# Graph attention on one core: logits of a block in one VectorE operation, and the slope product in PSUM

**Profiler page.** One profiled execution on the slowest core, in us unless ns is written; L12 is line 12 of the kernel. 1 busy time (PEld: TensorE's weight loads), 2 busy tenths in 40 slices (PEclk: granted clock), 3 DMA queues, 4 the chain that ended last, 5 costly groups with the idle time before them and its releaser, 6 DMA issues. The chain is left out here.

```text
span 2021.1 us, 19964 instructions
## 1 busy us (share of the span) xinstructions
PE 1541.9 (76%) x6828; PEld 630.6 (31%) x6828; DVE 1538.3 (76%) x1527; ACT 1180.6 (58%) x1276; POOL 200.8 (10%) x108
## 2 busy tenths in 40 slices
PE   3995757786658887677878878837946969999985
PEld 2662422332232223222222222213432333333332
DVE  5336628898848999899999999963198958888873
ACT  2663446665339996688988889820105944444432
POOL 0000047677400000000000000000000000000000
PEclk9997978999979998899999999977968979999997
DMA  7203512222212220444444344410003425555531
GB/s 285 73 1 142 213 42 58 63 69 66 81 66 87 100 84 22 146 133 148 167 155 157 126 156 161 132 63 8 0 1 140 168 78 177 168 169 168 172 115 42
DMA packets 74331, 222.46 MB, mean 110 GB/s; under 512 B 10019, under 2 KB 14254, under 8 KB 70382
## 3 DMA queue, kind: packets, MB, share of 16 engines
q1 hardware_dynamic: 74230, 221.18, 32.4%
HBM read 184.26 MB, written 36.90 MB: 109 GB/s over the span
## 5 line engine op out<-in xcount | busy, mean ns | idle before, releaser
L1351 ACT ACTIVATE l_E<-l_ps 128x1024 f32<-128x1024 f32 x256 | 252.7, 1012 | 31.7 <-PE l_ps L1300 31.3
L1345 ACT ACTIVATE l_ps<-l_X,l_ad 128x1024 f32<-128x1024 f32 x171 | 191.2, 1118 | 36.4 <-DVE l_X L1372 25.7
L873 DVE TENSOR_TENSOR_SCAN l_hs<-l_dA,l_state,l_dBu 128x512 f32<-128x512 f32 x128 | 156.9, 1268 | 54.3 <-POOL l_dBu L617 38.9
L1902 PE MATMUL l_acc<-l_W,l_hW 128*128 128x512 f32 x384 | 186.0, 607 | 12.6 <-DVE l_W L2042 6.1
L1311 PE MATMUL l_acc<-l_E,l_V 128*32 128x512 f32 x1024 | 140.9, 623 | 64.3 <-ACT l_E L1351 42.7
L1297 PE MATMUL l_ps<-l_rows,ident_b 128*128 128x512 bf16 x512 | 158.9, 393 | 39.0 <-DMA l_BT<-adj_masks 24.2
L1991 ACT ACTIVATE l_U<-l_ps,l_e 128x1024 f32<-128x1024 f32 x96 | 106.7, 1112 | 136.9 <-PE l_ps L1891 136.9
L1143 ACT ACTIVATE l_t<-l_masked,l_ad 128x1024 bf16<-128x1024 f32 x180 | 180.9, 1257 | 0.0
L2042 DVE TENSOR_TENSOR l_W<-l_U,adjT 128x1024 f32<-128x1024 f32 x96 | 117.4, 1223 | 60.3 <-ACT l_U L1991 59.8
L1372 DVE SCALAR_TENSOR_TENSOR l_X<-adjT,w_L_eW,l_AS 128x1024 f32<-128x1024 f32 x128 | 157.2, 1278 | 5.2 <-DMA l_AS<-l_as_rows 4.7
L1372 DVE SCALAR_TENSOR_TENSOR l_X<-adjT,w_L_eW,x_nat 128x1024 f32<-128x1024 f32 x128 | 157.4, 1279 | 0.3 <-ACT l_ps L1345 0.3
(11 more groups left out here) (332 smaller groups left out, 2496.9 us busy)
## 6 DMA issues: line engine op xcount, KB each, us to landing
l_BT<-adj_masks SPq DMA_DIRECT2D x128, 512.0 KB, 3.3
l_mk<-l_masks SPq DMA_DIRECT2D x96, 512.0 KB, 3.6
adjT<-in_adjT SPq DMA_DIRECT2D x16, 1024.0 KB, 5.8
l_bc<-l_b_rows SPq DMA_DIRECT2D x64, 256.0 KB, 3.1
adj_bf<-l_adj_b SPq DMA_DIRECT2D x32, 256.0 KB, 2.0
adj_masks<-l_mask SPq DMA_DIRECT2D x16, 512.0 KB, 2.9
l_masks<-l_neg SPq DMA_DIRECT2D x16, 512.0 KB, 2.9
l_masks<-l_BT SPq DMA_DIRECT2D x16, 512.0 KB, 3.7
```

The costliest lines, as they stand in the source:

```text
L873: v.tensor_tensor_scan(hs[:, g % HR, cb, :], dA[:, (CB * g + cb) % AR, :], dBu[:, g % 2, cb, :], state[:, g % DS, cb:cb + 1], ALU.mult, AL ...
L1345: act.activation(ps[:, g % PR, :, :].rearrange("p q c -> p (q c)"), X[:, g % XR, :], ACT.Prelu, bias=ad[:, jb, h:h + 1], alpha=0.2).then_i ...
L1351: act.activation(E[:, g % ER, :], ps[:, g % PR, :, :].rearrange("p q c -> p (q c)"), ACT.Exp).then_inc(s_e, 1)
L1902: mm = pe.matmul(acc[:, q, :], hW[:, jb, :], W[:, g % 2, ds(q * CH, CH)], start=jb == 0, stop=jb == NB - 1, skip_group_check=True)
```

**Timings so far.**

- Time, median of 3 runs: 2023.8 us (2022.13 to 2029.81)
- The profiled execution's own time: 2022.88 us
- Its span in the profile: 2021.1 us
- VectorE (DVE) busy over the span: 1538.3 us, 76%
- ScalarE (ACT) busy over the span: 1180.6 us, 58%
- TensorE (PE) busy over the span: 1541.9 us, 76%
- Stage of the change: from 829.8 to about 1326 us of the span

**Task.**

```python
# H = 8 heads, D = 16, ALPHA = 0.2, n = 2048
h = (x @ W.T).reshape(n, H, D)
a_src = jnp.einsum('nhd,hd->nh', h, attn_src)
a_dst = jnp.einsum('nhd,hd->nh', h, attn_dst)
attn = a_src[:, None, :] + a_dst[None, :, :]
attn = attn + adj_matrix[:, :, None] * edge_W[:, 0] + edge_b
mask = (adj_matrix > 0)[:, :, None]
attn = jnp.where(mask, attn, -jnp.inf)
attn = jnp.where(attn >= 0, attn, ALPHA * attn)
attn = jax.nn.softmax(attn, axis=1)
h_out = jnp.einsum('ijh,jhd->ihd', attn, h).reshape(n, H * D)
...
```

**Patch.** The logits of both units of a block become one operation of 2048 columns, and `X` becomes a ring of two whole blocks in place of three units. VectorE's product with 0.2 is written into the unit's slot of `ps`, where the maximum reads it and overwrites it; `Y` is gone, and the wait for the slot stands ahead of the product. VectorE's list now holds the logits one block ahead of the leaky operations.

```diff
@@ -1230,12 +1230,11 @@
 
     with ExitStack() as ctx:
         LEAKY_ON_VECTOR = (0, 0, 1)
-        PR, XR, ER, BR = 3, 3, 3, 2
+        PR, XR, ER, BR = 3, 2, 3, 2
         NU = H2 * UNITS
         AS0 = k.sb(ctx, "l2_AS", [P, N])
         AS = (AS0[:, :], k.x[:, :, :].rearrange("p b f -> p (b f)"))
-        X = k.sb(ctx, "l2_X", [P, XR, HALF])
-        Y = k.sb(ctx, "l2_Y", [P, HALF])
+        X = k.sb(ctx, "l2_X", [P, XR, N])
         E = k.sb(ctx, "l2_E", [P, ER, HALF])
         BT = k.sb(ctx, "l2_BT", [P, BR, N], BF16)
         sums = k.sb(ctx, "l2_sums", [P, CH])
@@ -1270,7 +1269,7 @@
                 for G in range(H2 * NB):
                     h, jb = divmod(G, NB)
                     if jb == 8 and 1 <= h < H2 - 1:
-                        sp.wait_ge(s_x, UNITS * h)
+                        sp.wait_ge(s_x, NB * h)
                         sp.wait_ge(s_as[(h + 1) % 2], 16 * ((h + 1) // 2))
                         sp.dma_start(AS[(h + 1) % 2], as_rows[h + 1].partition_broadcast(P)).then_inc(s_as[(h + 1) % 2], 16)
                     if G >= BR:
@@ -1339,10 +1338,10 @@
                     h, jb, half = of(g)
                     if on_vector[g]:
                         return
-                    act.wait_ge(s_x, g + 1)
+                    act.wait_ge(s_x, g // 2 + 1)
                     if g >= PR:
                         act.wait_ge(s_e, g - PR + 1)
-                    act.activation(ps[:, g % PR, :, :].rearrange("p q c -> p (q c)"), X[:, g % XR, :], ACT.Prelu, bias=ad[:, jb, h:h + 1], alpha=0.2).then_inc(s_la, 1)
+                    act.activation(ps[:, g % PR, :, :].rearrange("p q c -> p (q c)"), X[:, g // 2 % XR, ds(half * HALF, HALF)], ACT.Prelu, bias=ad[:, jb, h:h + 1], alpha=0.2).then_inc(s_la, 1)
 
                 def exps(g):
                     act.wait_ge(s_add, g + 1)
@@ -1361,28 +1360,27 @@
             def _(v):
                 v.wait_ge(s_z, 1)
 
-                def logits(g):
-                    h, jb, half = of(g)
-                    if g % UNITS == 0:
+                def logits(G):
+                    h, jb = divmod(G, NB)
+                    if jb == 0:
                         v.wait_ge(s_as[h % 2], 16 * (h // 2 + 1))
-                    if g == 2 * (NB - 2):
+                    if G == NB - 2:
                         v.wait_ge(k.s_again, 16)
-                    if g >= XR:
-                        wait_leaky(v, g - XR)
-                    v.scalar_tensor_tensor(X[:, g % XR, :], k.adj_rows(jb, half * HALF, HALF), w["L2_eW"][:, h:h + 1], AS[h % 2][:, ds(half * HALF, HALF)],
-                                           ALU.mult, ALU.add).then_inc(s_x, 1)
+                    if G >= XR:
+                        for half in range(2):
+                            wait_leaky(v, 2 * (G - XR) + half)
+                    v.scalar_tensor_tensor(X[:, G % XR, :], k.adj_rows(jb), w["L2_eW"][:, h:h + 1], AS[h % 2], ALU.mult, ALU.add).then_inc(s_x, 1)
 
                 def leaky(g):
                     h, jb, half = of(g)
                     n = vec_before[g]
-                    v.wait_ge(s_x, g + 1)
-                    if n:
-                        v.wait_ge(s_lv, n)
-                    v.tensor_scalar(Y[:, :], X[:, g % XR, :], ad[:, jb, h:h + 1], 0.2, ALU.add, ALU.mult).then_inc(s_sl, 1)
-                    v.wait_ge(s_sl, n + 1)
+                    x, out = X[:, g // 2 % XR, ds(half * HALF, HALF)], ps[:, g % PR, :, :].rearrange("p q c -> p (q c)")
+                    v.wait_ge(s_x, g // 2 + 1)
                     if g >= PR:
                         v.wait_ge(s_e, g - PR + 1)
-                    v.scalar_tensor_tensor(ps[:, g % PR, :, :].rearrange("p q c -> p (q c)"), X[:, g % XR, :], ad[:, jb, h:h + 1], Y[:, :], ALU.add, ALU.max).then_inc(s_lv, 1)
+                    v.tensor_scalar(out, x, ad[:, jb, h:h + 1], 0.2, ALU.add, ALU.mult).then_inc(s_sl, 1)
+                    v.wait_ge(s_sl, n + 1)
+                    v.scalar_tensor_tensor(out, x, ad[:, jb, h:h + 1], out, ALU.add, ALU.max).then_inc(s_lv, 1)
 
                 def copy_sums(h):
                     v.wait_ge(s_pv, NB * (h + 1))
@@ -1401,16 +1399,16 @@
                     v.tensor_tensor(hout[:, :, ds(h * HD, HD)].rearrange("p (c b) d -> p c b d", b=4), av[:, :, :, 0:HD],
                                     rv.unsqueeze(3).broadcast_to([P, 4, 4, HD]), ALU.mult).then_inc(s_ho, 1)
 
+                logits(0)
                 for g in range(NU):
-                    logits(g)
-                    if g >= 1 and on_vector[g - 1]:
-                        leaky(g - 1)
+                    if g % 2 == 0 and g + 2 < NU:
+                        logits(g // 2 + 1)
+                    if on_vector[g]:
+                        leaky(g)
                     if g >= UNITS and g % UNITS == 5:
                         copy_sums(g // UNITS - 1)
                     if g >= UNITS and g % UNITS == 12:
                         divide(g // UNITS - 1)
-                if on_vector[NU - 1]:
-                    leaky(NU - 1)
                 copy_sums(H2 - 1)
                 divide(H2 - 1)
```

**Estimate beforehand.** The prediction took VectorE's unbroken list in the second layer's attention as the bound: 45 us for the slower product less 19 us of saved logits starts, +26 us, gave 2050 us, range 2032 to 2060.

**After the run.** New time over old: 1.0509, so slower.

The changed kernel took 2127.0 us (median of 4 runs, 2125.3 to 2130.4) against 2023.5 us: the ratio is 1.0509, 95% interval 1.0487 to 1.0532. It is 103 us slower, where 26 us were forecast, and lies far above the range.

The account below looks back on a forecast made before the run.

Parts of the forecast that it names:

- the product's term: VectorE's slope product, second layer's attention: writing to PSUM takes it from 0.747 us to about 1.280 us; 0.53 us, 85 times, 45 us added.
- the term of the starts: VectorE's logits, second layer's attention: half of 256 starts go, 0.15 us saved per block, 128 times, 19 us off.
- the assumption about the list: VectorE's list in the second layer's attention stays unbroken, so added or removed operation time moves the stage's end directly.
- the wait for the PSUM slot: VectorE's list: two units of logits ahead of each leaky pair, so the earlier wait should rarely bind; no time added.
- ScalarE's reserve: Second layer's attention: ScalarE, with 40 us of reserve, keeps up, so changes to VectorE's operations move the stage's end.

**Why the prediction failed.**

The forecast was 2050 us, 26 us slower: 45 us for a slope product that runs at the slow pace in PSUM, less 19 us for half of the logits' starts, with VectorE running its list without gaps as before. The kernel took 103 us more. The direction was right, and so was the product's term; the term of the starts was too large, and the assumption about the list failed.

**The main cause is double: 45 us of slower work in VectorE's slope product, and about 54 us of new waits of VectorE, most of which come with the other half of the change, the logits in whole blocks and one block ahead.** The product in PSUM put alone into the kernel before took 2072.8 us, 45 to 47 us more. The changed kernel with only half of the product's columns, which brings the product back to 749 ns, still took 2069.9 us. In the profiles VectorE's waits for ScalarE in this stage rose from 13.3 to 67.5 us; they were 53.6 us with the halved product and 17.7 us with the product in PSUM alone.

**The product's price was right.** It went from 747 ns to 1283 ns, by 0.536 us, 85 times: 45.6 us, where 45 us were forecast from a product of the same width with its source in PSUM (1.280 us). Here only the destination lies in PSUM, and the pace is the same. The Trainium skill, page "VectorE: DVE Perf Modes", section "Why PSUM operands drop a tier", says that any PSUM operand takes an operation on fp32 down to one element per cycle; the 1283 ns against 747 ns agree.

**The saved starts were real but mis-sized, and were spent at once.** The forecast took 0.15 us per block, although its own figures, 2.39 us for two narrow operations and 2.29 less 0.1 us for a wide one, give 0.20 us; no reason for the lower value was stated. Measured, a wide operation lasts 2.35 us, not the 2.29 us of the other operation that was used (why they differ was not tested), and it holds VectorE for 2.27 us from its start to the next start (from 948.80 to 951.07 us in the changed kernel's trace). That saves 0.12 us per block, some 16 us in 128 blocks. With a ring of three blocks and the halved product, VectorE's list with its waits taken off was 12.7 us shorter than before. There 43 products wait for a slot, and a logits operation in front of a wait has nothing to overlap with; at 0.08 us each (2.35 less 2.27 us) that is an estimated 3 us, the difference. In the changed kernel the gain is lost again. Each logits operation behind a maximum waits for that maximum, which has just read the block that is to be overwritten, so the two no longer overlap: mostly 1.32 or 1.39 us from start to start, where 1.20 us were usual. The ring of three took this wait away, and the list became 13.9 us shorter.

**The step that failed was that the list would stay without gaps.** The prediction judged the wait for the PSUM slot and expected that it would rarely bind; it didn't look at the ring of logits. The wait for the slot rose from 12.6 to 25.9 us, and the ring's wait came on top. Before, three units turned in the ring, and each operation waited for one unit. Now a block is overwritten only when ScalarE and VectorE have read both units of the block before the last, and VectorE waited 41.6 us for ScalarE there, against 0.7 us. Logits in halves, with a wait for each half, brought that to 10.1 us and the time to 2100.4 us; a third block in the ring brought it to zero and the time to 2084.6 us (that block lies in the memory of the adjacency matrix, so part of the result is left out there).

ScalarE's reserve was not what failed: its own work in the stage was 439 us, and 434 us before. ScalarE came late after waits of its own for TensorE, and TensorE waited for VectorE's maximum, which stands behind the wide logits in the list. (How much of this loop the wide logits start, and how much the longer product, was not measured.) Before:

```profile
ACT l_E L1351 <- PE l_ps L1300: 31.3, 19, 4.5
PE l_ps L1297 <- DVE l_ps L1385: 12.0, 43, 0.4
```

and after:

```profile
ACT l_E L1350 <- PE l_ps L1299: 143.3, 85, 7.2
PE l_ps L1296 <- DVE l_ps L1383: 80.9, 45, 2.6
```

One turn of this loop in the changed kernel, from VectorE's maximum to VectorE's own wait for ScalarE:

```profile
952.39 1.29 DVE L1383 SCALAR_TENSOR_TENSOR l_ps<-l_X,l_ad,l_ps 128x1024 f32<-128x1024 f32 x1
953.73 0.81 PE L1296 MATMUL l_ps<-l_rows,ident_b 128*128 128x512 bf16 x2 [2.01 <-DVE l_ps L1383]
955.44 1.02 ACT L1350 ACTIVATE l_E<-l_ps 128x1024 f32<-128x1024 f32 x1 [1.44 <-PE l_ps L1299]
956.56 1.29 DVE L1381 TENSOR_SCALAR l_ps<-l_X,l_ad 128x1024 f32<-128x1024 f32 x1 [0.50 <-ACT l_E L1350]
```

**A second thing was not seen: one block ahead also means that everything else in the list comes later.** The copy of a finished head's sums now has two more units of logits in front of it. TensorE may not begin the next head before it, and waited 20.9 us for it before and 29.6 us in the changed kernel:

```profile
PE l_acc L1311 <- DVE l_sums L1391: 20.9, 7, 4.3
PE l_acc L1310 <- DVE l_sums L1389: 29.6, 7, 5.6
```

VectorE, soon through with the logits that it may do behind the copy, then runs into a PSUM slot that TensorE has not passed on. With a ring of three and the halved product 20 us of loss were left; the copy two units earlier turned them into a gain (2013.8 us, ratio 0.9942, interval 0.9925 to 0.9958), more than was to be undone.

The sum from the profiles: VectorE's list grew by 47.8 us (45.6 us of product, 13.9 us of lost overlap, less 12.7 us of starts, 46.8 us), and its waits by 54.1 us, together 102 us. The causes overlap: halving the product gave 57 us, the ring of three 42 us. Told by place, 31.1 of the 67.5 us of waits in the changed kernel fall within 13 us behind a copy of a head's sums, 12.6 us before, and 36.4 us elsewhere, 0.8 us before. The ring of three brought the part elsewhere to 8.1 us and left 28.3 us behind the copies (17.8 and 32.1 us with the product halved as well); logits in halves brought the two parts to 4.4 and 26.6 us. So most of the new waits inside a head belong to the ring. What the later copy, the slower product and the uneven order of the list each add to the rest is not shown exactly: the earlier copy was run only with the ring of three and the halved product.

**What to carry to other kernels.**

A wider operation also makes its buffer's ring coarser: count for each slot who must have read it and how long ago, not only the bytes, since two whole blocks held less than four halves with waits of their own. When an engine with no gaps gets a new order, follow also the small operations in its list that another engine waits for. Before an intermediate is moved from SBUF to PSUM to save memory, look for an operation of the same kind with one operand in PSUM in the profile: here its 1.280 us foretold the 1.283 us.

**What the runs showed of the hardware.**

The product of 1024 fp32 columns from SBUF was slowed by a destination in PSUM as much as another (with bf16 output) by a source there: 1283 and 1280 ns against 747 ns. Logits that waited for the maximum directly in front, on the same engine, started mostly 1.32 or 1.39 us after it in place of 1.20 us, a loss of 0.12 to 0.19 us of overlap. And TensorE's granted clock in the stage was 0.89 of full speed in the changed kernel, 0.97 before. In the lines below, from the changed kernel, TensorE waited 2.01 us for the maximum; the granted clock then was 0.50 (from 954.3 to 955.4 us), the lower of its two levels, and two matmuls took 1.06 us, where the same two, one unit earlier, took 0.59 us. Not every such wait did this: behind one of 2.19 us they took 0.59 us.

```profile
941.27 0.60 PE L1296 MATMUL l_ps<-l_rows,ident_b 128*128 128x512 bf16 x2 [2.19 <-DVE l_ps L1383]
941.71 0.59 PE L1299 MATMUL l_ps<-l_BT,ident_b 128*128 128x512 bf16 x2
...
951.13 0.59 PE L1299 MATMUL l_ps<-l_BT,ident_b 128*128 128x512 bf16 x2
953.73 0.81 PE L1296 MATMUL l_ps<-l_rows,ident_b 128*128 128x512 bf16 x2 [2.01 <-DVE l_ps L1383]
954.34 1.06 PE L1299 MATMUL l_ps<-l_BT,ident_b 128*128 128x512 bf16 x2
```

Such a slow turn holds a PSUM slot longer; what this adds by itself was not measured. It is not the main cause: with the product halved the granted clock in the stage was 0.96, and 42 to 46 us of the loss stayed.
